# A projection sum ahead of the last turn of o, and x tile loads between the blocks of a21, a22 and a12

**Profiler page.** How to read it: one execution, slowest core, us unless ns; L and a number is a source line. 1 busy time by engine, 2 the same in 40 slices (tenths; PEclk the granted TensorE clock), 3 DMA queues, 4 the chain that set the end, 5 groups by cost and what they waited for, 6 DMA issues and landing times. The chain is left out here.

```text
span 1982.6 us, 28869 instructions
## 1 busy us (share of the span) xinstructions
PE 1947.9 (98%) x10376; PEld 1588.1 (80%) x10376; DVE 1354.7 (68%) x1886; ACT 974.3 (49%) x1281; POOL 169.3 (9%) x92
## 2 busy tenths in 40 slices
PE   8999999999999999999999999999999999999997
PEld 6878888888877878888888888888778888888885
DVE  3234667666679976987777777566987777776446
ACT  3335666666667852645444445223654544445222
POOL 0001111121123322000000002000000000002000
PEclk9999999999999999999999999999999999999998
DMA  6458457657667459311111114654331111114222
GB/s 204 143 175 274 127 166 246 195 175 236 183 210 254 163 171 296 117 64 64 42 63 44 62 42 122 213 166 158 116 107 42 64 42 63 44 40 171 68 67 98
DMA packets 210002, 262.63 MB, mean 132 GB/s; under 512 B 106640, under 2 KB 164112, under 8 KB 205968
## 3 DMA queue, kind: packets, MB, share of 16 engines
q1 hardware_dynamic: 209936, 261.76, 40.9%
HBM read 198.82 MB, written 62.91 MB: 132 GB/s over the span
## 5 line engine op out<-in xcount | busy, mean ns | idle before, releaser
L883 PE MATMUL tile_ps<-x_hi,w_hi 128*128 128x512 f32 x768 | 302.8, 394 | 9.7 <-DVE x_lo L731 9.5
L883 PE MATMUL tile_ps<-x_lo,w_hi 128*128 128x512 f32 x768 | 300.0, 391 | 0.0
L883 PE MATMUL tile_ps<-x_hi,w_lo 128*128 128x512 f32 x768 | 299.9, 390 | 0.0
L736 DVE TENSOR_TENSOR w_lo<-w_raw,w_hi 128x1024 fp32r<-128x1024 f32 x96 | 124.5, 1297 | 232.8 <-ACT w_hi L585 230.9
L2284 PE MATMUL bank<-inner,down_hi 128*128 128x512 f32 x704 | 226.8, 394 | 1.4 <-DVE down_lo L1764 1.4
L2284 PE MATMUL bank<-inner,down_lo 128*128 128x512 f32 x672 | 215.3, 392 | 0.0
L2243 PE MATMUL bank<-s_hi,t_hi 128*128 128x512 f32 x504 | 199.8, 396 | 4.2 <-ACT first_sum L1500 2.6
L2243 PE MATMUL bank<-s_hi,t_lo 128*128 128x512 f32 x504 | 198.1, 393 | 0.0
L2243 PE MATMUL bank<-s_lo,t_hi 128*128 128x512 f32 x504 | 196.5, 390 | 0.0
L883 PEld LDWEIGHTS tile_ps<-x_hi,w_hi 128*128 128x128 f32 x768 | 144.8, 189 | 44.8 <-DVE w_lo L736 7.8
L883 PEld LDWEIGHTS tile_ps<-x_hi,w_lo 128*128 128x128 f32 x768 | 144.7, 188 | 30.4
(11 more groups left out here) (187 smaller groups left out, 3726.4 us busy)
## 6 DMA issues: line engine op xcount, KB each, us to landing
w_raw<-in_w_qkv SPq DMA_DIRECT2D x96, 512.0 KB, 3.7
pair_raw<-in_w_gu SPq DMA_DIRECT2D x84, 512.0 KB, 4.3
qkv_scratch<-stage SPq DMA_DIRECT2D x96, 256.0 KB, 3.1
down_raw<-in_w_d SPq DMA_DIRECT2D x32, 704.0 KB, 4.2
q_in<-qkv_scratch SPq DMA_DIRECT2D x8, 1024.0 KB, 7.0
k_in<-qkv_scratch SPq DMA_DIRECT2D x8, 1024.0 KB, 8.8
v_in<-qkv_scratch SPq DMA_DIRECT2D x8, 1024.0 KB, 11.4
o_scratch<-o_out SPq DMA_DIRECT2D x16, 512.0 KB, 8.0
```

The source lines that it names most:

```text
L736: nc.vector.tensor_tensor(w_lo[s][:], w_raw[s][:], w_hi[s][:].bitcast(F32), ALU.subtract).then_inc(w_ready[s], 1)
L883: last = nc.tensor.matmul(tile_ps[s][:], w[s][:, k, :], x[:, k, :], start=(k == 0 and n == 0), stop=(k == KT - 1 and n == 2))
```

**Timings so far.**

| | before |
|---|---|
| time, median of 3 runs (lowest to highest) | 1986.79 us (1986.17 to 1987.99) |
| profiled execution: time, span | 1984.35 us, 1982.6 us |
| TensorE busy | 1947.9 us (98%) |
| VectorE, ScalarE, GpSimd busy | 1354.7, 974.3, 169.3 us |
| mean granted TensorE clock | 0.996 |
| HBM read, written | 198.82 MB, 62.91 MB |

**Task.**

```python
q, k, v = [(x @ W.T + b).reshape(B, S, 32, 32) for W, b in ((Wq, bq), (Wk, bk), (Wv, bv))]
scores = einsum('bshd,bsgd->bshg', q, k) / sqrt(32)
attn = softmax(where(scores > 0.001, scores, -inf))
out = einsum('bshg,bsgd->bshd', attn, v).reshape(B, S, 1024)
x = layernorm(x + out @ Wo.T + bo)
inter = silu(x/128 @ w_gate.T) * (x/128 @ w_up.T)          # 2752 wide
inter_q = trunc(clip(inter * 128, -128, 127))
down = inter_q @ w_down.T
x = layernorm(x + trunc(clip(down * 128, -128, 127)))
```

**Modification.** In the attention tail the sum of the projection with x becomes a function of its own, `sum_rows`. In the last step it is called before the last `turn_o`; in the other steps it stays where it was, behind `split_o`. In the queue's program for the later tiles the loads of the next x tiles, the stores of the first two late tiles and the loads of the next o tiles, which followed the four groups of blocks, stand between those groups.

```diff
-        def norm(t, u, next_batch):
+        def sum_rows(t, u):
             at_step = t * NORM_STEPS
             dve.wait_ge(proj_done, t + 1)
...
             nc.vector.tensor_tensor(y_tok[u][:], proj_ps[u][:], x_tok[u][:], ALU.add).then_inc(norm_step, 1)
+
+        def norm(t, u, next_batch):
+            at_step = t * NORM_STEPS
             dve.wait_ge(norm_step, at_step + 1)
...
             turn_o(t + TAIL - 1)
             if last:
+                sum_rows(t, u)
                 turn_o(t + TAIL)
             else:
                 split_o(t + 1, 1 - u)
+                sum_rows(t, u)
             norm(t, u, None if last else t + (TAIL + 1))
...
         load_x_op(0, "a11")
+        load_x_tile(0, 0)
         load_half_x("a21", made["s3"], sums_in[0])
+        store_tile(0, 0)
+        load_next_o(sp, 1, 0)
         load_half_x("a22", made["s1"], sums_in[1])
+        load_x_tile(0, 1)
         load_x_op(0, "a12")
-        for u in range(2):
-            load_x_tile(0, u)
-            store_tile(0, u)
-            load_next_o(sp, 1, u)
+        store_tile(0, 1)
+        load_next_o(sp, 1, 1)
         load_rest()
```

**Estimate beforehand.** TensorE, busy 98% of the span, was taken as the bound; its 3.4 us lead becomes idle time, later rows cost 1.3 to 2.6 us and low clock up to 1.5: about 1.6 us slower, 1988.4 us, range 1984.2 to 1992.2.

**After the run.** New time over old: 1.0024, so close to no change.

| | before | after |
|---|---|---|
| time, median of 15 runs (lowest to highest) | 1986.41 us (1981.48 to 1989.4) | 1992.12 us (1986.14 to 1995.34) |
| ratio after to before, 95% interval | | 1.0024 (1.0016 to 1.0033) |
| profiled execution: time, span | 1984.35 us, 1982.6 us | 1990.98 us, 1989.2 us |
| TensorE busy | 1947.9 us | 1947.7 us |

The kernel became slower by about 5 us: 5.7 by the medians, 4.8 by the ratio (3.2 to 6.6 over its interval). TensorE's busy time over the whole span is the same, so the difference is idle time.

A forecast was written before the change was run, and what follows sets the result against it.

The forecast's parts named there:

- The step that predicted this delay: VectorE's first sums: 2.1 MB put ahead of their blocks, about 5.4 us; they start near 769.4 instead of 763.94 us.
- The saving at the end of attention: TensorE's 2.09 us wait for the last projection's sum: about 1.9 us freed, about 1.5 us more from full clock.
- this lead: TensorE about 3.4 us ahead after attention; it becomes idle time because VectorE is packed from the later tile on.
- The term that was mis-sized: Tile behind the first sums: normalised rows ready near 780 instead of 778.09 us; delay of 1.3 to 2.6 us stays.
- The clock: TensorE at the wait for that tile's rows: longer idle may lower the clock again, for up to 1.5 us.
- The sum: Whole kernel, all terms together: about 1.6 us slower.
- The way to the other side: Loads: transfers overtake, blocks land by about 766 us, about 2.5 us of the lead survive: 1984.3 us.
- The chances: Whole kernel: faster by over 0.2% 0.12, within 0.2% 0.62, slower by over 0.2% 0.26.

**Why the prediction was right in its mechanism and too low in its size.**

The prediction said 1988.4 us, 1.6 us slower, with the likeliest outcome within 0.2% of before. Measured were 1992.12 us, slower by 0.24% (interval 0.16 to 0.33%), 4.8 us: the right direction, but three times the forecast loss, and only 0.1 us inside the upper end of its range (1984.2 to 1992.2). That the range held was luck; that TensorE would be slowed by late blocks was not. Times and waits below are compared over one stretch of the traces, from the start of the last probs-by-v products, where attention ends, to the first matmul of the feed-forward part: 77.20 us before, 83.22 us after.

**The main cause.** The change asks for the blocks of a22 behind a store of normalised rows, a store of turned rows and an o tile, 512 KB each, and also behind an x tile. VectorE's first sums need those blocks, the third late tile stands behind the sums in VectorE's program, and TensorE needs that tile's rows. Counted from the start of the stretch, the sums start 6.2 us later (44.6 instead of 38.4 us), and TensorE waits 7.82 us instead of 0.96. With a22 asked for ahead of the stores and the o tile, all else as changed, the sums start at 39.7 us, TensorE waits 1.04 us, the stretch gives back 7.9 us, and the kernel took 1986.08 us, 0.05% over before (-0.05 to 0.15%). With only the requests changed and the sum in its old place, the kernel is still 4.1 us slower than before by the medians (3.8 by the ratio) and 5.6 us in the stretch. With the third late tile ahead of the sums, TensorE's wait at that tile is gone, the stretch takes 77.14 us and the kernel 1986.29 us.

**The step that predicted this delay** was right in kind and near in size: it took the four transfers to be 2.1 MB at 385 GB/s, 5.4 us. Measured were 6.2 us in the changed kernel and 5.3 with the requests changed alone. The Trainium skill, "DMA: Bandwidth & Descriptors", section "Queues, rings and completion order", says that each DMA engine consumes the descriptors of a ring in order; the runs agree, since the same blocks came 4.9 us earlier once three of those transfers stood behind them.

**The saving at the end of attention** was predicted at 1.9 us of idle time and 1.5 us of low clock. The gap shrank by 1.89 us, and the granted clock stayed at 1.00. That this lead would turn into idle time, since VectorE sets the pace there, was right too: with the sum moved alone, the stretch took 77.68 us against 77.20, and the kernel 1986.6 us against 1985.33 (0.08% slower, -0.01 to 0.18%).

**The term that was mis-sized** is the delay that is left when the tile's rows are ready, put at 1.3 to 2.6 us; it was 3.8 us. The prediction let the two sums take 4.6 us as before. They took 6.7: the second one took 4.36 us instead of 2.29, because, late as it was, it met GpSimd's add on the second x tile (773.13 to 776.71 us). In the traces of all six kernels the second sum takes 4.36 to 4.38 us in the three where it meets that add and 2.29 in the three where it does not. Before, that add ran beside the tile's normalising op (2.13 us instead of 0.81), so the collision came to lie at another place instead of going away. The prediction allowed for the normalising op to lose its stretch, but not for the sum to gain one. The account, from the stretch's start: sums 6.2 us later, 2.1 longer, less the 2.75 us that the tile no longer waits for its x, less 1.6 that the tile itself takes less, makes 3.9, against 3.8 measured.

**The clock** was put at up to 1.5 us, and this term was too small as well. Behind the 7.82 us wait the eight transposes took 0.77 us more than at full clock (1.62 against 0.85 us to the next matmul), and the next five pairs of matmuls 1.40 us more (3.79 against 2.39): 2.2 us. So 3.8 of late rows and 2.2 of low clock make the 6.0 us of the stretch. TensorE's own account agrees: waits of 8.3 us (0.20, 7.82 and 0.3 without a releaser in the profile) and 2.2 us of low clock, against 3.05 us of waits (2.09 and 0.96) and 1.5 us of low clock before; the difference is 5.9 us.

**The sum** of 1.6 us does not follow from the two terms. A delay of 1.3 to 2.6 us and a low clock of up to 1.5 us give 1.3 to 4.1 us, and the prediction took a value near the low end without saying why. Even the upper end stays below the 4.8 us of the time and the 6.0 us of the stretch.

**The way to the other side**, that transfers overtake and the blocks land by 766 us, did not happen: the sums waited until 772.18 us, 6.2 us later than before within the stretch.

**The chances** gave 0.62 to a difference within 0.2% and 0.26 to what came. They hung on a sum of 1.6 us; 3.8 us of late rows and 2.2 of low clock put the case over that bound of 4.0 us, though not by much: the interval of the time begins at 3.2 us.

**What to carry to other kernels.**

Here, with the transfer engines full (a share of 1.0 and more), an early request for something not yet needed was paid for by the blocks that stood behind it, 6.2 us for 2.1 MB. So find the transfer whose landing ends a wait on the path, and count the bytes that a new order puts ahead of it. Then follow the late data through the in-order program of the engine that takes it; here a tile that needed none of it was held up, and moving that tile ahead removed its wait. A lead won on the busiest engine is worth nothing where another engine sets the pace a little later: 1.9 us won at one wait came back as idle time at the next. Last, look at what late work will now run beside: the delayed sum met an add of another engine and took 4.36 us instead of 2.29.

**What the runs showed of the hardware that was not expected.**

VectorE and GpSimd slowed each other, and the ends look as if they took turns at the on-chip memory. In the changed kernel GpSimd's add, 2.4 us where it runs alone, started at 773.13 us during VectorE's first sum and ended at 776.71 us, 2.24 us behind that sum's end (774.47). VectorE's second sum, started at 774.50 us, ended at 778.86 us: 2.15 us behind the end of the add, about its own 2.29 us. Where the third late tile was done ahead of the sums, the next tile's normalising op started at 786.30 us beside an add that ended at 788.27 us, and took 2.52 us instead of 0.81; it ended 0.55 us behind the add. The Trainium skill, "SBUF — State Buffer", section "Who interferes with whom", says that the port pair which these two engines share is an exclusive lock: whoever issues first gets it for the whole instruction, and the other is blocked. The ends of the two sums and the add fit that to within 0.2 us, the normalising op's end less well (0.55 us where its own time is 0.81; spans on GpSimd are rough). That a VectorE operation takes longer beside such an add is shown by the second sum's 2.29 us wherever the add came at another time; the lock itself is argued from these times, not shown.

The length of an idle stretch did not tell alone whether TensorE's clock fell. With the sum moved alone, a wait of 2.94 us had the transposes (1.62 us instead of 0.85) and the first pair of matmuls (1.00 instead of 0.55) behind it at about half rate; with the third late tile ahead of the sums, a wait of 3.80 us had none, and its windows from 785 to 795 us show a granted clock of 1.00. What tells them apart was not tried.
